# A two-layer decoder on eight cores: whole-tile score maxima, reordered attention bodies, and an opening with earlier context keys, ScalarE masks, a first norm by logarithm and two DMA queues

## The chip, the cores and the metric

The kernel runs on all 8 cores of one Trainium2 chip. The batch of 32 sequences is split: each core takes 4 sequences of 64 tokens, and the cores don't talk to each other. The metric is the device time of the slowest core in microseconds (us). Engines: PE is TensorE (matrix products, results in PSUM), DVE is VectorE, ACT is ScalarE, POOL is GpSimd, SP is the engine that here only issues DMAs. Each works through its own list of instructions in order, and they wait for one another by semaphores.

## The reference

The model dimension is 128, with 16 heads of 8. Every sublayer adds its input and is followed by a layer norm (no weights, eps 1e-5).

```python
# layer 0
A: y = x + linear_attention(x)       # phi = elu + 1 on q and k; q, k, v by W_qkv; no output projection used
B: y = x + attention(q of x, k and v of ctx; causal)         # softmax, 16 heads
C: y = x + sum of 2 shared experts / 2 + top-2 of 4 routed experts (ReLU, 512 wide)
# layer 1
D: y = x + attention(x with rotary positions; causal)
E: y = x + attention(q of x, k and v of ctx; relative bias, key mask)
F: y = x + router weight * one expert (GELU, 512 wide)       # softmax router over 8, the last expert
# after each of A..F: layernorm(y) = (y - mean) / sqrt(var + 1e-5)
```

(How the kernel reads each sublayer; the six norms are numbered 0 to 5 in it.)

## The kernel before, in words

A core holds N = 256 tokens as T = 2 tiles of 128 (two sequences each). Everything stays on the chip between the loads at the start and the two stores at the end. Stages follow each other: linear attention (A), attention B, experts C, attention D, attention E, expert F. Nothing plans the order: each engine's list is written out by hand, and semaphores tie the lists together. An instruction whose semaphore is late holds up everything behind it on its engine.

*Loads.* SP issues nearly all of them, in this order (lines 268 to 289): xT, then after POOL's memset of `row` the biases `row` (one partition, 3.5 KB), the rest of `pa` (identity, masks, q weights of A), the context ctxT, the first part of `pb` (key and value weights of B), x, the rest of `pb`, the key mask in two DMAs, and then weights of experts, `pc`, b2 and rel. ACT issues only the first part of `pa` (line 641).

*Opening on PE* (`lin_project` and what follows). Seven matmuls on zeros fill the time until data is there (`keep_busy`; such fills stand in many places). Four bias products need `row` (L309, L311), then come k, v (L316, L319) and q (L323). `lin_state`, three fills, `lin_out`, then `project_context` for B and for E: keys into columns 256 to 511 of a bank, and sixteen small products for the values; ACT may read the keys only after the values too. Then `turn_x(0, 0)` (a transpose of the normed x), the causal mask as a product, the q projection, and the scores: tile 0 half 0, project tile 1, tile 0 half 1, mask, tile 1 half 0, mask, tile 1 half 1.

*A norm* is `collect` (bn_stats), `variance` (bn_aggr) on DVE, a `deviation`, and `normalize` on DVE. The deviation is either Ln and Exp on ACT (norms in `BY_LOG`, now 1, 2, 3) or a power on POOL, for which DVE adds eps first (norms 0, 4, 5).

*Masked keys of B.* The heads' keys are laid out by eight products of the keys with a mask column (`mask_keys_B`): three on ACT (L667), five on DVE (L924).

*An attention body.* There are two tiles and, per tile, two halves of eight heads, each with its own PSUM bank of 128x512 scores. DVE takes for each half the maximum over 64 keys (`maximum`, L944) and subtracts it (`shift`, L958); ACT exponentiates (L718); PE transposes the probabilities (`turn_probs`, L429); ACT, or DVE for tile 1 half 0, copies them out (`take_probsT`); PE multiplies by the values (`attend`, L438); DVE divides (`divide_heads`); PE transposes (`turn_heads`, L445); ACT copies (`take_headsT`); PE adds the residual (`open_out`) and projects (`project_out`, L449); the norm follows. After D, the scores of E start inside D's body, on banks that ACT and DVE filled with the relative bias (`seed`).

*The end.* F's router is a softmax over 8: DVE's `router_shift` (L1026, L1028), a power on POOL (L1164), DVE's `router_weight`. DVE does each step for both tiles before the next step; then norm 5 by POOL's power, and two stores.

Of the kernel before, what the change touches and what calls it, by code (L numbers as in the profile page):

```python
# [34 lines left out]
BY_LOG = (1, 2, 3)  # L35
# [9 lines left out]
KEYS_B_ACT, KEYS_B_DVE = range(0, 3), range(3, 8)  # L45
# [51 lines left out]
def normed(n, t):  # L97

    return n * T + t + 1


def build(nc, x, xT_in, ctxT_in, pack_a, pack_b, pack_c, rows, w_experts, b2_rows, rel_table, key_mask, out):
    with ExitStack() as ctx:
# [73 lines left out]
        ps_s = [[bank(f"ps_s{t}{i}") for i in range(HALVES)] for t in range(T)]  # L177
# [21 lines left out]
        s_context_mm, s_kT, s_vBE = names("context_mm", "kT", "vBE")  # L199
# [8 lines left out]
        s_eps, s_log = names("eps", "log_var")  # L208
# [87 lines left out]
        def _(pe):  # L296
# [47 lines left out]
            def project_context(i, n):  # L344
# [3 lines left out]
                pe.matmul(ps_s[1][i][:, N:2 * N], W(f"{n}_wk"), ctxT[:], start=True, stop=True)  # L348
# [83 lines left out]
            def attend(lay, t, half):  # L432
                pe.wait_ge(s_probsT[half], lay.tile(t))
                if lay is not LAYER_D:
                    pe.wait_ge(s_vBE, (lay is LAYER_E) + 1)
# [22 lines left out]
            def attention_body(lay, following=None):  # L458
# [11 lines left out]
                turn_heads(lay, 0)  # L470
                open_out(lay, 0)
                turn_probs(lay, 1, 1)
# [4 lines left out]
                if following:  # L477
                    turn_x(n, 0)
                    turn_heads(lay, 1)
                else:  # L480
                    turn_heads(lay, 1)
                    turn_x(n, 0)
                open_out(lay, 1)
                keep_busy(ps_t[0], 1)
                if following:
                    project(following, 0)
                    project_out(lay, 1)
                    scores(following, 0, 0)
                    scores(following, 0, 1)
                    keep_busy(ps_t[0], 2)  # L490
                    turn_x(n, 1)
                    project(following, 1)
                    for half in range(HALVES):
                        scores(following, 1, half)
                else:
                    if lay is LAYER_E:
                        gate(1, 0)
                    project_out(lay, 1)
# [141 lines left out]
        def _(act):  # L640
# [105 lines left out]
            def attention_body(lay, following=None):  # L746
                exponentiate(lay, 0, 0)
                if following:
                    seed(0, 0)
# [584 lines left out]
```

## Time and profile before

| what | value |
|---|---|
| median of 3 runs | 97.58 us (97.43 to 97.63) |
| the profiled execution's own time | 97.58 us |
| its span, slowest core (core 1) | 95.4 us |
| spans of the 8 cores | 94.1 to 95.4 us |
| PE busy | 83.9 us (88%), 698 matmuls |
| DVE busy | 50.3 us (53%) |
| ACT busy | 47.6 us (50%) |
| POOL busy | 23.2 us (24%) |

How to read it: the span runs from the first to the last instruction of a core. A busy PE is not a PE at its peak, and part of its work is fills. "L429" is line 429 of the kernel. In a timeline row the first number is the start, the second how long the group lasted from its first to its last instruction, then engine, line, operation, output <- inputs and count; what stands in brackets is how long the engine had been idle before it, and what released it. Engines written SPq, ACTq issue DMAs. An fp32 matmul appears as two records.

### The profile page before, as it was taken

How to read it: one execution, taken by the hardware profiler on the slowest of the kernel's cores; microseconds unless marked ns; L12 is line 12 of the kernel's file. 1: busy time of each engine (PE TensorE's matmuls, PEld its weight loads, DVE VectorE, ACT ScalarE, POOL GpSimd, SP SyncE). 2: the span in 40 equal slices, each digit the busy share in tenths (PEclk: the TensorE clock that was granted, in tenths of full speed). 3: DMA queues.
4: the chain of work that ended last, by engine and by line, in shares of the span. 5: the costliest groups of instructions: out<-in, count | busy, mean ns of one | idle time of the engine just before them, and what ended most of it. 6: DMA issues, size and time to landing. Idle time of an engine off the chain costs nothing.

```text
span 95.4 us, 1874 instructions; the slowest of 8 cores (94.1 to 95.4 us)
## 1 busy us (share of the span) xinstructions
PE 83.9 (88%) x698; PEld 59.7 (63%) x698; DVE 50.3 (53%) x164; ACT 47.6 (50%) x122; POOL 23.2 (24%) x31
## 2 busy tenths in 40 slices
PE   6998988999999899999999999999895999998400
PEld 2693633247768699999999783467541488586300
DVE  0207892992633039802204665996639676353671
ACT  5033075828446645545552448896562485554200
POOL 7310065000019700000000027980000000129440
PEclk9999999999999999999999999999999999999985
DMA  2899999999800000000000000000000000000001
GB/s 36 163 254 295 254 304 330 304 312 227 227 31 7 0 0 3 0 0 0 7 0 0 0 0 0 0 7 0 0 0 0 0 7 0 0 0 0 0 0 55
DMA packets 3049, 6.73 MB, mean 71 GB/s; under 512 B 353, under 2 KB 1633, under 8 KB 3042
## 3 DMA queue, kind: packets, MB, share of 16 engines
q1 hardware_dynamic: 2754, 6.44, 24.5%
q10 hardware_dynamic: 288, 0.20, 0.7%
q8 instruction: 5, 0.08, 0.3%
q14 instruction: 2, 0.02, 0.1%
HBM read 6.50 MB, written 0.13 MB: 70 GB/s over the span
## 4 chain that ended last, share of the span: by engine, by line
PE 67%; DVE 17%; POOL 5%; issue 5%; ACT 4%; POOLq 1%; ACTq 0%
PE ps_s L537 9%; PE ps_s L415 8%; PE ps_s L553 6%; PE ps_m L438 6%; PE ps_s L300 4%; PE ps_t L429 4%; PE ps_m L553 4%; POOL g_exp L1164 3%; PE ps_m L300 3%; DVE x_new L917 2%; DVE row_max L944 2%; PE ps_s L528 2%; DVE heads L886 2%; PE ps_t L553 2%; PE ps_m L372 2%
## 5 line engine op out<-in xcount | busy, mean ns | idle before, releaser
L743 ACT ACTIVATE shifted<-ps_s,pc 128x256 f32<-128x256 f32 (+1 forms) x36 | 14.5, 425 | 11.7 <-PE ps_s L537 8.0
L537 PE MATMUL ps_s<-xT,w_ff 128*128 128x256 f32 x40 | 11.9, 380 | 0.0
L944 DVE TENSOR_REDUCE row_max<-ps_s 128x8 f32<-128x512 f32 x12 | 8.2, 686 | 4.2 <-PE ps_s L415 4.2
L1147 POOL TENSOR_TENSOR rstd<-var_eps,minus_half 128x1 f32<-128x1 f32 x6 | 3.4, 568 | 25.7 <-DVE var_eps L899 25.6
L958 DVE TENSOR_TENSOR shifted<-ps_s,row_max 128x512 f32<-128x512 f32 x12 | 8.3, 691 | 0.4
L553 PE MATMUL ps_s<-w_ff,shifted 128*128 128x128 f32 x48 | 8.1, 281 | 0.1
L553 PEld LDWEIGHTS ps_s<-w_ff,shifted 128*128 128x128 f32 x48 | 7.4, 191 | 1.0 <-ACT shifted L743 0.5
L1189 POOL TENSOR_TENSOR k_heads_D<-qkT,pa 128x512 f32<-128x512 f32 x2 | 2.1, 1050 | 24.4 <-DVE qkT L939 24.4
L718 ACT ACTIVATE probs<-shifted 128x512 f32<-128x512 f32 x12 | 7.2, 629 | 1.0 <-DVE shifted L958 0.8
L429 PE MATMUL ps_t<-pa,probs 128*128 128x128 f32 x48 | 7.5, 278 | 0.2 <-ACT probs L718 0.2
L1198 POOL TENSOR_TENSOR rel_keys<-rel,key_neg 128x1024 f32<-128x1024 f32 x2 | 4.6, 2346 | 12.0 <-DMA rel<-in_rel_table 12.0
L723 ACT COPY probsT<-ps_t 128x512 f32<-128x512 f32 x9 | 5.3, 587 | 4.4 <-PE ps_t L429 4.3
L415 PE MATMUL ps_s<-k_heads_B,qT 64*64 64x512 f32 x32 | 6.7, 613 | 0.8 <-ACT qT L704 0.4
L429 PEld LDWEIGHTS ps_t<-pa,probs 128*128 128x128 f32 x48 | 5.5, 140 | 2.1 <-ACT probs L718 1.2
L300 PE MATMUL ps_s<-nothing 128*128 128x512 bf16 x14 | 5.4, 506 | 0.9 <-POOL nothing L1202 0.9
L537 PEld LDWEIGHTS ps_s<-xT,w_ff 128*128 128x128 f32 x40 | 6.1, 192 | 0.0
L528 PE MATMUL ps_s<-xT,w_ff 128*128 128x128 f32 x32 | 5.3, 287 | 0.4 <-issue 0.4
L553 PEld LDWEIGHTS ps_m<-w_ff,shifted 128*128 128x128 f32 x32 | 4.8, 191 | 0.4
L553 PE MATMUL ps_m<-w_ff,shifted 128*128 128x128 f32 x32 | 4.9, 274 | 0.0
L528 PEld LDWEIGHTS ps_s<-xT,w_ff 128*128 128x128 f32 x32 | 4.2, 191 | 1.0 <-issue 0.6
L300 PE MATMUL ps_m<-nothing 128*128 128x512 bf16 x15 | 4.7, 381 | 0.0
L553 PE MATMUL ps_t<-w_ff,shifted 128*128 128x128 f32 x32 | 4.6, 283 | 0.1
(175 smaller groups left out, 155.4 us busy)
## 6 DMA issues: line engine op xcount, KB each, us to landing
w_ff<-in_w_experts SPq DMA_DIRECT2D x7, 512.0 KB, 12.2
pc<-in_pack_c SPq DMA_DIRECT2D x1, 605.0 KB, 9.4
rel<-in_rel_table SPq DMA_DIRECT2D x2, 256.0 KB, 15.5
b<-in_b_rows SPq DMA_DIRECT2D x1, 448.0 KB, 15.8
pb<-in_pack_b SPq DMA_DIRECT2D x1, 289.5 KB, 5.0
pa<-in_pack_a SPq DMA_DIRECT2D x1, 204.5 KB, 3.8
pb<-in_pack_b SPq DMA_DIRECT2D x1, 128.5 KB, 4.2
xT<-in_xT SPq DMA_DIRECT2D x1, 128.0 KB, 2.7
```

The source lines that it names most:

```text
L300: pe.matmul(bank_[:], nothing[:].broadcast_to([P, P]), nothing[:].broadcast_to([P, 512]), start=True, stop=True)
L415: mm = pe.matmul(ps_s[t][half][batch(b), :], q[rows_, batch(b)], k_heads[lay.name][rows_, t * BT + b, :, :], start=False, stop=True, skip_ ...
L429: mm = pe.transpose(ps_t[half][:, i * P:(i + 1) * P], probs[:, t, first:first + 2, :], ident)
L438: mm = pe.matmul(ps_m[t][batch(b), i * 2 * HV:(i + 1) * 2 * HV], probsT[:, t, i, batch(b)], v_heads[lay.name][:, t * BT + b, i, :], start= ...
L528: pe.matmul(h_bank[j % 3][:, tok(t)], w1(expert(f, 0), j), xT[:, 1 + 3 * f, tok(t)], start=True, stop=True).then_inc(s_mm1, 1)
L537: pe.matmul(h_bank[j % 3][:, 0:N], w1(e, j % FB), xT[:, 1 + 3 * f, :], start=True, stop=True)\
L553: pe.matmul(acc_bank[group][t][:, t * D:(t + 1) * D], h[:, (f * C_BLOCKS + j) % RING, tok(t)], w2(e, j % FB), start=first and (t == 0 or g ...
L718: act.activation(probs[:, t, some, :], shifted[:, t, some, :], ACT.Exp, scale=HD**-0.5 if lay is not LAYER_E else 1.0).then_inc(s_exp, 1)
L723: act.copy(probsT[:, t, half * PAIRS:(half + 1) * PAIRS, :], ps_t[half][:])\
L743: act.activation(h[:, k % RING, some], h_bank[j % 3][:, some], ACT.Relu if f == 0 else ACT.Gelu, bias=W("C_b1" if f == 0 else "F_b1")[:, j ...
L944: dve.tensor_reduce(row_max[:, t, half * HH:(half + 1) * HH], ps_s[t][half][:].rearrange("p (h k) -> p h k", k=S), AX.X, ALU.max).then_inc ...
L958: dve.tensor_tensor(shifted[:, t, some, :], ps_s[t][half][:].rearrange("p (h k) -> p h k", k=S), row_max[:, t, some].unsqueeze(2).broadcas ...
```

## The change

Constants: norm 0 goes by logarithm (`BY_LOG = (0, 1, 2, 3)`), and so does tile 1 of norm 5 (`LAST = (5, 1)`), by its own semaphore. ACT masks five keys of B, DVE three.

Loads: ACT issues ctxT and the first part of `pb` behind its own; SP issues the rest of `pa` ahead of the wait for POOL's memset and ahead of `row`.

Opening: the keys of the context are projected apart from the values, for B between `lin_state` and `lin_out`, and each of the two has a semaphore of its own. ACT takes the keys, masks four, does deviation(0, 0), masks the fifth, does deviation(0, 1), then takes xT. DVE, no longer ACT, takes B's values. Scores of both halves of a tile of B stand side by side on PE.

Bodies: one maximum per tile over both banks (now one PSUM tensor) in place of one per half; order of PE, ACT and DVE changed at the places that the diff shows; in D, divide_heads(1) goes ahead of the first normalize; in E, project_out(1) goes ahead of the gate and router_shift(0) ahead of the second statistics; take_q(E, 1) stands behind the first exponential. F goes tile by tile on DVE.

```diff
-BY_LOG = (1, 2, 3)
+BY_LOG = (0, 1, 2, 3)
+LAST = (5, 1)
-KEYS_B_ACT, KEYS_B_DVE = range(0, 3), range(3, 8)
+KEYS_B_ACT, KEYS_B_DVE = range(0, 5), range(5, 8)
...
+        ps_s_tile = [ctx.enter_context(nc.psum_tensor(f"ps_s{t}", [P, HALVES * 512], F32)) for t in range(T)]
+        ps_s = [[ps_s_tile[t][:, i * 512:(i + 1) * 512] for i in range(HALVES)] for t in range(T)]
...
             sp.dma_start(xT_0[:], xT_in).then_inc(s_xT_in, 16)
+            sp.dma_start(pa[:, FIRST_A:], pack_a[:, FIRST_A:]).then_inc(s_pa, 16)
             sp.wait_ge(s_row_zero, 1)
             sp.dma_start(row[0:1, :], rows).then_inc(s_rows, 16)
-            sp.dma_start(pa[:, FIRST_A:], pack_a[:, FIRST_A:]).then_inc(s_pa, 16)
-            sp.dma_start(ctxT[:], ctxT_in).then_inc(s_ctx_in, 16)
-            sp.dma_start(pb[:, 0:FIRST_B], pack_b[:, 0:FIRST_B]).then_inc(s_pb_first, 16)
...
-                keep_busy(ps_m[0], 2)
+                if lay is not LAYER_E:
+                    keep_busy(ps_m[0], 2 if lay is LAYER_B else 3)
                 turn_probs(lay, 0, 0)
-                keep_busy(ps_m[1], 2)
+                keep_busy(ps_m[1], 1)
...
                 turn_heads(lay, 0)
+                turn_probs(lay, 1, 1)
                 open_out(lay, 0)
-                turn_probs(lay, 1, 1)
...
+                turn_heads(lay, 1)
                 open_out(lay, 1)
+                turn_x(n, 0)
+                project_out(lay, 1)
...
-            keep_busy(ps_s[1][1], 3)
+            project_context_keys(0, "B")
+            keep_busy(ps_s[1][1], 1)
             for t in range(T):
                 lin_out(t)
-            project_context(0, "B")
-            project_context(1, "E")
-            keep_busy(ps_s[0][0], 2)
+            project_context_values(0, "B")
+            project_context_keys(1, "E")
+            project_context_values(1, "E")
             pe.wait_ge(s_const, 1)
+            masks(LAYER_B, 0)
+            keep_busy(ps_t[0], 1)
             turn_x(0, 0)
-            masks(LAYER_B, 0)
...
             scores(LAYER_B, 0, 0)
+            scores(LAYER_B, 0, 1)
             project(LAYER_B, 1)
-            scores(LAYER_B, 0, 1)
...
+            for half in range(HALVES):
+                scores(LAYER_B, 1, half)
...
             act.dma_start(pa[:, 0:FIRST_A], pack_a[:, 0:FIRST_A]).then_inc(s_pa_first, 16)
+            act.dma_start(ctxT[:], ctxT_in).then_inc(s_ctx_in, 16)
+            act.dma_start(pb[:, 0:FIRST_B], pack_b[:, 0:FIRST_B]).then_inc(s_pb_first, 16)
...
             take_context()
+            mask_keys_B(KEYS_B_ACT[0:4])
+            deviation(0, 0)
+            mask_keys_B(KEYS_B_ACT[4:])
+            deviation(0, 1)
             take_xT(0, 0)
             take_q(LAYER_B, 0)
             take_xT(0, 1)
-            take_values_B()
+            take_context_E()
             take_q(LAYER_B, 1)
-            take_context_E()
...
                 exponentiate(lay, 0, 0)
-                if following:
-                    seed(0, 0)
+                if lay is LAYER_E:
+                    take_q(LAYER_E, 1)
...
             feed_forward(1)
+            act.preload_act_table_set("natural_log_exp_and_others")
+            deviation(*LAST)
...
+            def maximum(lay, t):
+                dve.wait_ge(s_scores, lay.unit(t, 1))
+                dve.tensor_reduce(row_max[:, t, :], ps_s_tile[t][:].rearrange("p (h k) -> p h k", k=S), AX.X, ALU.max)\
+                    .then_inc(s_max, 1)
...
                 for t in range(T):
+                    maximum(lay, t)
                     for half in range(HALVES):
-                        if lay is not LAYER_E or t + half:
-                            maximum(lay, t, half)
                         shift(lay, t, half)
...
+                divide_heads(1, lay)
+                normalize(n, 0, y_sum[0])
...
+                if lay is LAYER_E:
+                    router_shift(0)
...
             collect(0, 0, y_A[:, 0, :])
+            variance(0, 0)
+            lin_divide(1)
             lin_residual(1)
-            variance(0, 0)
             dve.wait_ge(s_y_A, 2)
             collect(0, 1, y_A[:, 1, :])
+            normalize(0, 0, y_A[:, 0, :])
             variance(0, 1)
             mask_keys_B(KEYS_B_DVE[0:2])
-            normalize(0, 0, y_A[:, 0, :])
-            mask_keys_B(KEYS_B_DVE[2:3])
             normalize(0, 1, y_A[:, 1, :])
-            mask_keys_B(KEYS_B_DVE[3:])
+            mask_keys_B(KEYS_B_DVE[2:])
+            take_values_B()
...
-                for t in range(T):
-                    deviation(0, t)
...
-            for t in range(T):
-                deviation(5, t)
+            deviation(5, 0)
```

## Rows read from the trace of the kernel before

**Rows 1.** The cores: span and mean granted TensorE clock.
```profile
core 0: 94.1 us, clock 0.992
core 1: 95.4 us, clock 0.983
```
**Rows 2.** The page: the chain that ended last, by engine.
```profile
PE 67%; DVE 17%; POOL 5%; issue 5%; ACT 4%; POOLq 1%; ACTq 0%
```
**Rows 3.** The timeline of core 1, 0 to 26 us: start, duration, what.
```profile
0.73 0.37 SPq L268 DMA_DIRECT2D xT<-in_xT  x1
...
1.63 0.29 SPq L270 DMA_DIRECT2D row<-in_rows  x1
...
1.96 0.35 SPq L271 DMA_DIRECT2D pa<-in_pack_a  x1
...
3.41 1.19 PEld L309 LDWEIGHTS ps_t<-row 128*128 128x128 f32 x4 [0.28 <-DMA row<-in_rows]
3.84 1.06 PE L309 MATMUL ps_t<-row 128*128 128x128 f32 x4
```
**Rows 4.** DMA issues: KB each, median us from issue to landing.
```profile
pa<-in_pack_a SPq DMA_DIRECT2D x1, 204.5 KB, 3.8
...
mask_in<-in_key_mask SPq DMA_DIRECT2D x2, 32.0 KB, 4.1
```
**Rows 5.** The chain in order of time, core 1: start, length, what.
```profile
4.04 0.85 PE ps_t L309 x4
...
5.75 0.85 PE ps_t L316 x4
6.61 0.63 PE ps_s L319 x4
```
**Rows 6.** The timeline of core 5, from 3 us.
```profile
3.74 0.61 PE L309 MATMUL ps_t<-row 128*128 128x128 f32 x4
```
**Rows 7.** The timeline of core 1, the first norm.
```profile
12.33 1.31 ACT L667 ACTIVATE k_heads_B<-kT_B,pa 128x256 f32<-128x256 f32 x3
...
13.28 0.34 DVE L917 TENSOR_SCALAR x_new<-y_A,mean_var,rstd 128x128 f32<-128x128 f32 x1
...
14.10 0.27 ACT L697 COPY xT<-ps_m 128x128 f32<-128x128 f32 x1 [0.46 <-PE ps_m L357]
```
**Rows 8.** The timeline of core 1, layer B.
```profile
15.36 1.08 PE L415 MATMUL ps_s<-k_heads_B,qT 64*64 64x512 f32 x4 [0.35 <-ACT qT L702]
...
16.49 0.69 DVE L944 TENSOR_REDUCE row_max<-ps_s 128x8 f32<-128x512 f32 x1 [1.83 <-PE ps_s L415]
...
19.44 1.08 PE L415 MATMUL ps_s<-k_heads_B,qT 64*64 64x512 f32 x4
...
21.29 0.69 DVE L958 TENSOR_TENSOR shifted<-ps_s,row_max 128x512 f32<-128x512 f32 x1
...
22.88 1.15 ACT L718 ACTIVATE probs<-shifted 128x512 f32<-128x512 f32 x2
...
24.37 0.33 PE L445 MATMUL ps_m<-pa,heads 128*128 128x128 f32 x1
```
**Rows 9.** The timeline of core 1, the scores of layer E.
```profile
70.19 1.19 PE L415 MATMUL ps_s<-k_heads_B,qT 64*64 64x512 f32 x8
...
73.90 1.19 PE L415 MATMUL ps_s<-k_heads_B,qT 64*64 64x512 f32 x8 [0.36 <-ACT qT L704]
```
**Rows 10.** The timeline of core 1: a deviation on ACT, then the end.
```profile
53.36 0.29 ACT L691 ACTIVATE log_var<-mean_var,eps 128x1 f32<-128x1 f32 x1 [2.23 <-DVE mean_var L908]
...
53.69 0.20 ACT L693 ACTIVATE rstd<-log_var 128x1 f32<-128x1 f32 x1
...
85.40 0.16 DVE L1026 TENSOR_REDUCE g_max<-ps_m 128x1 f32<-128x8 f32 x1
...
85.96 3.35 POOL L1164 TENSOR_TENSOR g_exp<-base_e,g_shifted 128x8 f32<-128x8 f32 x2 [0.93 <-DVE g_shifted L1028]
...
92.42 0.59 POOL L1147 TENSOR_TENSOR rstd<-var_eps,minus_half 128x1 f32<-128x1 f32 x1 [0.45 <-DVE var_eps L899]
...
93.05 0.35 DVE L917 TENSOR_SCALAR x_new<-y_F,mean_var,rstd 128x128 f32<-128x128 f32 x1 [0.45 <-POOL rstd L1147]
```

More of the change, by code:

```diff
@@ L342, in lin_out, with project_context_keys, project_context_values @@
                 mm.then_inc(s_lin_out, 1)
-            def project_context(i, n):
+            def project_context_keys(i, n):
                 pe.wait_ge(s_ctx_in, 16)
                 pe.wait_ge(s_pb_first if n == "B" else s_pb, 16)
-                pe.matmul(ps_s[1][i][:, N:2 * N], W(f"{n}_wk"), ctxT[:], start=True, stop=True)
+                if n == "B":
+                    pe.wait_ge(s_v_lin, 1)
+                pe.matmul(ps_s[1][i][:, N:2 * N], W(f"{n}_wk"), ctxT[:], start=True, stop=True)\
+                    .then_inc(s_context_keys, 1)
+            def project_context_values(i, n):
+                if n == "B":
+                    pe.wait_ge(s_kT, 1)
                 for b in range(BC):
@@ L691, in deviation @@
                 act.activation(log_var[:, t, :], mean_var[:, t, 1:2], ACT.Ln, bias=eps[:]).then_inc(s_log, 1)
-                act.wait_ge(s_log, (n - BY_LOG[0]) * T + t + 1)
-                act.activation(rstd[:, t, :], log_var[:, t, :], ACT.Exp, scale=-0.5).then_inc(s_rstd, 1)
+                if (n, t) == LAST:
+                    act.wait_ge(s_log, len(BY_LOG) * T + 1)
+                else:
+                    act.wait_ge(s_log, (n - BY_LOG[0]) * T + t + 1)
+                act.activation(rstd[:, t, :], log_var[:, t, :], ACT.Exp, scale=-0.5)\
+                    .then_inc(s_rstd_last if (n, t) == LAST else s_rstd, 1)
             def take_xT(n, t):
@@ L763, in attention_body @@
                     deviation(lay.norm + 1, 0)
+                take_headsT(lay, 1)
+                take_xT(lay.norm + 1, 0)
                 if following:
-                    take_xT(lay.norm + 1, 0)
-                take_headsT(lay, 1)
-                if not following:
-                    take_xT(lay.norm + 1, 0)
-                if following:
+                    seed(1, 1)
                     take_q(following, 0)
-                    seed(1, 1)
-                if not following:
+                else:
                     act.wait_ge(s_pc, 16)
-                    for j in range(2):
+                    for j in range(3):
                         activate(lay is LAYER_E, j, t=0)
@@ L778, in attention_body @@
                 if not following:
-                    for j in range(2, HALF_BLOCKS):
-                        activate(lay is LAYER_E, j, t=0)
+                    activate(lay is LAYER_E, 3, t=0)
                 take_xT(lay.norm + 1, 1)
-                if following:
-                    take_q(following, 1)
             def take_gate():
@@ L927, in mask_keys_B, with take_values_B @@
                     last.then_inc(s_kh["B"], 1)
+            def take_values_B():
+                dve.wait_ge(s_context_mm, 1)
+                for odd in range(2):
+                    rows_ = slice(odd * S, (odd + 1) * S)
+                    last = dve.tensor_copy(v_heads["B"][rows_, :, :, odd * HV:odd * HV + HD],
+                                           ps_s[1][0][rows_, 0:N].rearrange("p (b i m) -> p b i m", b=BC, m=HD))
+                last.then_inc(s_vB, 1)
             def rope_products(t, i):
@@ L954, in shift @@
             def shift(lay, t, half):
-                dve.wait_ge(s_max, lay.unit(t, half))
+                dve.wait_ge(s_max, lay.tile(t))
                 some = slice(half * HH, (half + 1) * HH)
@@ L989, in attention_body @@
                 variance(n, 1)
-                if lay is LAYER_D:
-                    maximum(LAYER_E, 0, 0)
                 normalize(n, 1, y_sum[1])
@@ L1090, in feed_forward_F @@
                     variance(5, t)
-                for t in range(T):
                     normalize(5, t, y_F[:, t, :])
```

67 lines of the change are left out of this document (25 added, 42 removed).

## The prediction

> **What bounds the kernel now.** I read the cores first. The profiled execution took 97.58 us, which is also the median of the three runs; its span on the slowest core is 95.4 us, so 2.2 us lie around it, and my sum starts at 97.58. Cores 0 and 1 do the same work, yet core 1 is 1.3 us longer [rows 1]. The chain that ended last gives TensorE (PE) two thirds [rows 2], but most of that is the expert stage (31.6 to 52.4 us), where PE never stops and no line changes. So the change can only gain ahead of it, in the opening and layer B, and behind it, in layers D and E and the last norm. There the chain is made of handovers between PE, DVE and ACT, and the timeline has to be read row by row.
>
> The opening of core 1: PE fills until 4.04, does the bias matmuls of `row` (L309 first, 0.85 for its four), and then the first products [rows 5]. `row` is asked for at 1.63 and is there at 3.4, so PE never lacks it [rows 3]. The four L309 matmuls take 1.06 here and 0.61 on core 5: core 1 is then at the lower clock level (1.2 GHz) and core 5 at the upper (2.4) [rows 3, 6]. Core 1 reaches the upper level within L319, near 6.9. This is the 1.3 us between the cores, and the time of the kernel is that of its unluckiest core.
>
> **The change, part by part.**
>
> *The order of SP's DMAs* (the term that speaks against the change). SP now issues `pa`'s rest right behind xT, at 0.73 + 0.37 = 1.10, not at 1.96, and `row` behind it at 1.63 as before [rows 3]. The trace says that a small transfer waits for the large ones ahead of it: mask_in, 32 KB, took 4.1 us, while `row`, which had only xT ahead, took 1.8 [rows 3, 4]. `pa`'s rest took 3.8 us to land [rows 4], so it lands at about 4.9, and `row` with it. PE wants `row` at 4.04: it waits 0.86. The lower bound is 0 (`row` overtakes), the upper 1.7 (`pa` lands no earlier than its present 5.76, as ctxT and pb's first part now move beside it on ACT's queue). I take 0.86. The Trainium skill, "DMA: Bandwidth & Descriptors", section "Queues, rings and completion order", says that each DMA engine consumes a queue's descriptors in ring order; by that `row` waits, and by overtaking it would not, and the sum would be 1.3 lower. The mask_in row agrees with the rule.
>
> *The clock behind that wait.* PE now stands still for 0.86 us before the clock has risen on core 1. If the rise comes at 6.9 all the same, L316 and L319 (0.85 and 0.63 now [rows 5]) run mostly at the upper level, and 0.45 comes back. If it is put off, L319 takes 0.85 (+0.2) and L323 about 0.4 more; part of this hides beside DVE's chain, and I take +0.4, with bounds of -0.45 and +0.9 (low until the attention's state is used). On both cores of the rows the rise came during unbroken PE work, so I lean to "put off". The skill, "TensorE: Matmul & The Clock Gate", section "Part 1: The HAM clock gate", says that the gate is set by how busy PE has recently been. A wait ahead of the rise would by that rule hold the clock low; without it the 0.45 comes back and the sum would be 0.85 lower. Opening together: +1.3, between 0 and +2.6.
>
> *ACT's two more DMA issues* (about 0.4 each, as on SP) push its table load from 1.2 to 2.0. It ends by 3.3, and the first exponential comes after 6: nothing. SP's later issues leave some 1.2 us earlier; the weights are wanted after 26 us: nothing. The fills cut from PE (three to one, two to one) stand where PE waits anyway: nothing, as the key projection takes their place.
>
> *First norm by logarithm, keys early.* On DVE, variance(0,0) now stands ahead of lin_divide(1). From the y_A of tile 0, done at 11.35, the statistics (0.28) and aggregate (0.18) end at 11.9. ACT has kT_B by 9.9 instead of 12.2 and four masks at 0.43 each [rows 7] by 11.7, so it is free: Ln 0.29 and Exp 0.20 [rows 10] give 12.5, and the normalize starts at 12.7, not 13.28 [rows 7]. But ACT's deviation(0,1) stands ahead of take_xT(0,0) and ends only at 13.7. So xT starts at 13.76 and not at 14.10 [rows 7]: a gain of 0.34. If the key projection came as late as now, ACT's five masks (2.15) would end 1 us after 13.28 and be the next wait.
>
> *Score order in layer B.* Now the two halves of a tile are apart: L415 takes 1.08 per half, with a projection or a mask between, and the last starts at 19.44 [rows 8]. Put side by side, as in layer E, eight take 1.19 [rows 9]. After: tile 0's scores 15.02 to 16.2, project 16.14, masks 16.56 and 16.88, tile 1's scores 17.2 to 18.4. The values of B on DVE (two copies, 0.8) are done by 15.2, those of E and kT_E on ACT by 16.4: hidden. PE is thus free 2.1 us earlier, and what is late next is DVE. Whole-tile maximum: no row has 128x1024. Twice 0.69 [rows 8] is 1.38 and the upper bound; with the fixed part counted once, as the 128x1 reduction of 0.16 shows [rows 10], it is 1.22; half of 1.38 is the lower. I take 1.22. Maximum 16.26 to 17.48, shifts to 18.20 and 18.80, maximum to 19.95, shifts to 20.67 and 21.28. Today the last ends at 21.98 [rows 8], only 0.7 later. But today ACT exponentiates tile 1 from 22.88 [rows 8], since it stands behind tile 0's probsT copies, which wait for PE. After: exponentials of tile 0 end at 18.86 and 19.46, PE turns them at 18.9 and 19.5, ACT copies to 20.12 and 20.74, attend ends 21.4, tile 1's exponentials end 21.4 and 22.0. turn_heads(0) starts at 22.07, not 24.37 [rows 8]: a gain of 2.3, which holds the 0.34 above. The rest of B has the same handovers: deviation(1,1) behind three activations costs 0.1 to 0.2, and putting open_out behind turn_probs(1,1) gives as much. Layer B: -2.3; bounds -0.7 (last shift alone) and -2.6. PE-bound experts carry it on unchanged.
>
> *Layers D and E.* The whole-tile maximum makes the first exponential 0.5 later and the last shift 0.2 earlier per tile. In E, take_q(E,1) stands behind exponentiate(E,0,0), so tile 1's scores start at about 74.2, not 73.90 [rows 9], although x_new(3,1) is 1.3 earlier (divide_heads and normalize no longer stand behind a maximum). Followed through: E's turn_heads(0) is 0.3 earlier, its second attend 0.5. project_out(1) now runs ahead of gate(1,0), router_shift(0) ahead of the second statistics: the router's first power begins at about 84.7 (85.96 now), the second, 1.68 later at present [rows 10], at 86.97 (87.6 now), and they no longer bound. DVE then goes tile by tile. From 86.95: weight of tile 0 1.05, y_F, statistics, aggregate, variance 1.16, the power on POOL 0.6, normalize 0.3, weight of tile 1 1.0, y_F to aggregate 0.99, Ln and Exp 0.57 against POOL's 0.59 [rows 10]. Last normalize: 92.62, now 93.05 [rows 10]. That is -0.4, bounds +0.2 and -1.0. The extra table load (1.28) runs on ACT from 88.2 and is hidden by 2.5 us.
>
> Sum: 97.58 + 1.3 - 2.3 - 0.4 = **96.2**.
>
> **Rivals.**
> *A, the opening costs nothing much.* `row` overtakes, or the clock rises at 6.9 and repays half the wait. For it: core 1's rise does not depend on `row`. Against it: mask_in's landing. Cost 0 to 0.4: 94.9 to 95.3, say 95.1.
> *B, the other side: layer B gains only at the last shift.* ACT and DVE serve each other through PE's fixed order; if tile 0's copies (behind turn_probs) hold tile 1's exponentials as they do now, only the 0.7 of the last shift is left. 97.58 + 1.3 - 0.7 - 0.4 = 97.8, slower. It decides if tile 1's first exponential starts later than 22.4 less the opening's delay; for it stands that it is 1.5 behind its shift today, against it that PE's 20.52 there comes from the scores alone [rows 8].
> *C, the opening at its worst.* `row` at 5.76 and a low clock to the end of the first attention: +2.6 for +1.3, 97.5, within 0.2 of no change.
> *D, the tail gives nothing.* The serial tile-by-tile order eats the router's gain: 96.6.
>
> **Chances.** Forecast 0.45 (own range 95.7 to 96.8), A 0.26, B 0.10, C 0.07, D 0.12. A measurement of this kernel can tell about 0.2% (0.2 us) from no change. Faster: forecast, A, D and a little of C, 0.85; same 0.05; slower 0.10. The range leaves out B's end and the lowest of A: 94.9 to 97.4.
>
> **What would show it.** PE's L309 waiting for the DMA of `row` until 4.9 (right) or starting at about 3.8 (A). L316 at 1.06 for four and L323 long on the slowest core (clock put off). turn_heads(0) of layer B 1.0 earlier than 24.37 (2.3 less 1.3); at 23.7 or before without the wait, rival A would show 22.1 to 22.5, and rival B 25. A whole-tile maximum of 1.2. In the end ACT's Ln and Exp behind a table load that is long done. The forecast is wrong if the maximum takes over 1.4, if take_xT(0,0) waits for more than deviation(0,1), or if the experts' stage is not the same 20.8 us.

## The result: slightly slower, with the profile after

The changed kernel takes 98.11 us (median; single runs 96.69 to 98.82), the kernel before on the same chip 97.53. The ratio is 1.0038, with a 95% interval of 1.0022 to 1.0054: slower by 0.4% (0.6% by the medians), where 96.2 and a gain of 1.4% were forecast. Ratios, here and below, leave out each kernel's slow runs, in which one die is over 1% longer than the other at a lower clock or the time is over 1.5% above the kernel's fastest, so a median over all runs can lie beside its ratio. The profiled execution took 98.1 us, 1.8 of it around a span of 96.3.

The cores come first again, as in [rows 1].

```profile
core 0: 91.9 us, clock 0.988
...
core 2: 96.3 us, clock 0.975
```

Before, the eight cores lay between 94.1 and 95.4. Now the fastest has gained 2.2 us and the slowest has lost 0.9. The program and its work are the same on each, so the change made the work shorter and the luck of a core more expensive. The page's chain of the slowest core, by engine (compare [rows 2]), has an item that was not there:

```profile
PE 62%; DVE 17%; ACT 6%; DMA 4%; issue 4%; POOL 3%; POOLq 1%; ACTq 0%; DVEq 0%
```

The 4% are one DMA, the 3.5 KB of `row`. Next the timeline of core 2, the slowest, after the change (columns as in [rows 3]):

```profile
1.17 0.41 SPq L272 DMA_DIRECT2D pa<-in_pack_a  x1
...
1.64 0.32 SPq L274 DMA_DIRECT2D row<-in_rows  x1
...
5.54 1.22 PE L310 MATMUL ps_t<-row 128*128 128x128 f32 x4 [1.49 <-DMA row<-in_rows]
...
7.40 1.06 PE L317 MATMUL ps_t<-pa,xT 128*128 128x128 f32 x4
...
11.75 0.81 PE L341 MATMUL ps_m<-state,phi_q 128*64 128x144 f32 x8
...
17.00 1.19 PE L424 MATMUL ps_s<-k_heads_B,qT 64*64 64x512 f32 x8 [0.35 <-ACT qT L716]
18.23 1.22 DVE L970 TENSOR_REDUCE row_max<-ps_s 128x16 f32<-128x1024 f32 x1 [0.85 <-PE ps_s L424]
...
22.72 1.17 ACT L732 ACTIVATE probs<-shifted 128x512 f32<-128x512 f32 x2
24.21 0.33 PE L454 MATMUL ps_m<-pa,heads 128*128 128x128 f32 x1
...
69.97 1.19 PE L424 MATMUL ps_s<-k_heads_B,qT 64*64 64x512 f32 x8
...
73.18 0.63 ACT L732 ACTIVATE probs<-shifted 128x512 f32<-128x512 f32 x1 [1.46 <-DVE shifted L984]
...
74.01 1.75 PE L424 MATMUL ps_s<-k_heads_B,qT 64*64 64x512 f32 x8 [1.54 <-ACT qT L718]
75.69 1.11 PE L438 MATMUL ps_t<-pa,probs 128*128 128x128 f32 x4
...
80.08 0.33 PE L454 MATMUL ps_m<-pa,heads 128*128 128x128 f32 x1
...
91.14 0.35 DVE L934 TENSOR_SCALAR x_new<-y_F,mean_var,rstd 128x128 f32<-128x128 f32 x1 [0.67 <-POOL rstd L1165]
91.40 0.15 DVE L1055 TENSOR_REDUCE g_sum<-g_exp 128x1 f32<-128x8 f32 x1
...
93.98 0.35 DVE L934 TENSOR_SCALAR x_new<-y_F,mean_var,rstd 128x128 f32<-128x128 f32 x1 [0.66 <-ACT rstd L706]
```

And the same places on core 0, which was lucky:

```profile
4.48 0.71 PE L310 MATMUL ps_t<-row 128*128 128x128 f32 x4 [0.43 <-DMA row<-in_rows]
...
5.47 0.61 PE L317 MATMUL ps_t<-pa,xT 128*128 128x128 f32 x4
...
8.97 0.81 PE L341 MATMUL ps_m<-state,phi_q 128*64 128x144 f32 x8
...
21.42 0.33 PE L454 MATMUL ps_m<-pa,heads 128*128 128x128 f32 x1
...
71.22 1.19 PE L424 MATMUL ps_s<-k_heads_B,qT 64*64 64x512 f32 x8 [1.54 <-ACT qT L718]
72.34 0.66 PE L438 MATMUL ps_t<-pa,probs 128*128 128x128 f32 x4
...
75.66 0.33 PE L454 MATMUL ps_m<-pa,heads 128*128 128x128 f32 x1
```

One row of the kernel before, core 1, was not shown yet, `lin_out`:

```profile
9.66 0.81 PE L340 MATMUL ps_m<-state,phi_q 128*64 128x144 f32 x8
```

Now each stretch is a difference. Numbers without a row above are rows of the same timelines.

| stretch | before, core 1 | after, core 2 | after minus before |
|---|---|---|---|
| start to `lin_out` | 9.66 | 11.75 | +2.09 |
| to B's turn_heads(0) | 24.37 | 24.21 | -2.25 |
| to the first product of D | 52.24 | 52.08 | 0.0 |
| to E's scores of tile 0 | 70.19 | 69.97 | -0.06 |
| to E's turn_heads(0) | 78.95 | 80.08 | +1.35 |
| to the last normalize | 93.05 | 93.98 | -0.20 |

The sum is +0.93, and the span grew by 0.9. The two plus signs are about the wait for `row` and PE's clock behind it, and about PE's clock in layer E. In the opening the four products of L317 take 1.06 on core 2 and 0.61 on core 0, which is the lower (1.2 GHz) and the upper level (2.4 GHz). `row` reached core 2's PE 1.06 us later than core 0's (5.54 and 4.48), but `lin_out` comes 2.78 later (11.75 and 8.97): the other 1.72 arise behind it, where core 2's products run at the lower level. In layer E all eight cores wait 1.54 for take_q(E, 1), and on core 2 (and core 1) the eight score products behind that wait take 1.75, not 1.19, and the four turns behind them 1.11, not 0.66. The view of stretches says the same for core 2 (the granted clock is the last number but two):

```profile
72.00:76.00 4.00, 2.46 (x13) 0.70 (x13) 1.91 (x4) 1.31 (x3) 0.00 (x0) 0.81 0.00 0
76.00:80.00 4.00, 3.98 (x46) 3.05 (x44) 2.83 (x5) 2.22 (x4) 0.00 (x0) 0.76 0.02 4
```

A mean of 0.81 and 0.76 means that the clock stood at half for part of both stretches; on core 0 both have 1.00. From E's first scores to its turn_heads(0) core 2 needs 10.11 us and core 0 8.48 (67.18 to 75.66): the fall costs 1.63. The kernel before never waited so long there (0.36 [rows 9]) and shows no fall.

### The profile page after: what moved, and what is told of

Its sections match the earlier page's. It is cut to its first block, busy times and chain, and to the rows that moved or that the text cites. A ratio compares the mean times of both kernels' runs of the same rounds, so it can differ in the third digit from the quotient of the medians.

```text
span 96.3 us, 1855 instructions; the slowest of 8 cores (91.9 to 96.3 us)
## 1 busy us (share of the span) xinstructions
PE 82.2 (85%) x689; PEld 59.6 (62%) x689; DVE 49.7 (52%) x155; ACT 50.4 (52%) x129; POOL 21.3 (22%) x28
## 4 chain that ended last, share of the span: by engine, by line
PE 62%; DVE 17%; ACT 6%; DMA 4%; issue 4%; POOL 3%; POOLq 1%; ACTq 0%; DVEq 0%
PE ps_s L543 9%; PE ps_m L447 7%; PE ps_s L559 6%; PE ps_t L438 6%; PE ps_s L424 5%; DMA row<-in_rows 4%; DVE row_max L970 4%; PE ps_m L559 4%; PE ps_t L559 3%; PE ps_s L534 3%; PE ps_m L458 2%; DVE shifted L984 2%; ACT probs L732 2%; DVE heads L900 2%; POOL g_exp L1180 2%
## 5 line engine op out<-in xcount | busy, mean ns | idle before, releaser
L970 DVE TENSOR_REDUCE row_max<-ps_s 128x16 f32<-128x1024 f32 x6 | 7.3, 1220 | 4.1 <-PE ps_s L424 4.1
L438 PE MATMUL ps_t<-pa,probs 128*128 128x128 f32 x48 | 8.4, 303 | 0.5 <-ACT probs L732 0.4
L438 PEld LDWEIGHTS ps_t<-pa,probs 128*128 128x128 f32 x48 | 6.0, 154 | 3.4 <-issue 1.6
L984 DVE TENSOR_TENSOR shifted<-ps_s,row_max 128x512 f32<-128x512 f32 x12 | 7.7, 685 | 0.2
L424 PE MATMUL ps_s<-k_heads_B,qT 64*64 64x512 f32 x32 | 5.3, 677 | 2.1 <-ACT qT L718 1.5
L1165 POOL TENSOR_TENSOR rstd<-var_eps,minus_half 128x1 f32<-128x1 f32 x3 | 1.7, 564 | 21.5 <-DVE var_eps L913 21.5
L701 ACT ACTIVATE log_var<-mean_var,eps 128x1 f32<-128x1 f32 x9 | 2.6, 293 | 5.9 <-DVE mean_var L909 3.6
L301 PE MATMUL ps_s<-nothing 128*128 128x512 bf16 x10 | 4.3, 555 | 0.9 <-POOL nothing L1218 0.9
```

The lines of the kernel that those rows point to most:

```text
L424: mm = pe.matmul(ps_s[t][half][batch(b), :], q[rows_, batch(b)], k_heads[lay.name][rows_, t * BT + b, :, :], start=False, stop=True, skip_ ...
L438: mm = pe.transpose(ps_t[half][:, i * P:(i + 1) * P], probs[:, t, first:first + 2, :], ident)
L970: dve.tensor_reduce(row_max[:, t, :], ps_s_tile[t][:].rearrange("p (h k) -> p h k", k=S), AX.X, ALU.max)\
L984: dve.tensor_tensor(shifted[:, t, some, :], ps_s[t][half][:].rearrange("p (h k) -> p h k", k=S), row_max[:, t, some].unsqueeze(2).broadcas ...
```

## The experiments

My theory after the result: (1) `row`, now behind `pa`'s rest, comes so late that PE stands still and its clock rises late, on the unluckiest core; (2) take_q(E, 1) behind exponentiate(E, 0, 0) makes PE stand still for 1.5 us in layer E, and on some cores the clock falls; (3) everything else does what was forecast. The rival: the reordered bodies or the maximum cost time themselves.

**Load order alone, on the changed kernel.**

```diff
+            sp.wait_ge(s_row_zero, 1)
+            sp.dma_start(row[0:1, :], rows).then_inc(s_rows, 16)
             sp.dma_start(pa[:, FIRST_A:], pack_a[:, FIRST_A:]).then_inc(s_pa, 16)
-            sp.wait_ge(s_row_zero, 1)
-            sp.dma_start(row[0:1, :], rows).then_inc(s_rows, 16)
```

> The changed kernel with one thing undone: SP issues `row` ahead of the rest of `pa` again (ctxT and the first part of pb stay on ACT's queue). Theory W (the opening's loss is `row` waiting behind pa's rest, and the clock that stays low behind that wait): PE's first bias product starts at about 3.8 with no wait for the DMA of `row`, the clock rises by 6.9 us on every core instead of up to 9.7, and the slowest core's opening is 2 us shorter. A low-clock stretch in layer E may remain on some cores (about 1.3 us), so 96.0 to 96.8 us against 97.5 before and 98.1 changed. Rival (the new order of the bodies or the early keys cost the time, and the wait would only have hidden them): 97.6 or more, with the scores of layer B no earlier than 15.3.

Measured: 96.22 us, ratio to before 0.987 (0.984 to 0.991). `row` is now there at 3.6 to 4.4 on all cores. That is still later than in the kernel before, where it was there by 3.4 to 3.5 on seven cores and by 4.0 on the eighth: ctxT and the first part of `pb` are still on ACT's queue here. The same execution is a clean test of (2), because cores 5 and 3 run alike up to the wait. Timeline of core 5:

```profile
72.31 1.19 PE L424 MATMUL ps_s<-k_heads_B,qT 64*64 64x512 f32 x8 [1.54 <-ACT qT L718]
...
76.75 0.33 PE L454 MATMUL ps_m<-pa,heads 128*128 128x128 f32 x1
```

and of core 3:

```profile
72.05 2.08 PE L424 MATMUL ps_s<-k_heads_B,qT 64*64 64x512 f32 x8 [1.54 <-ACT qT L718]
...
78.11 0.33 PE L454 MATMUL ps_m<-pa,heads 128*128 128x128 f32 x1
```

Core 3 is 0.26 ahead at the scores and 1.36 behind at turn_heads(0): the same wait, 1.62 lost by the clock alone.

**The wait for `row` covered by fills.** `START_FILL = 7` becomes 11 on the changed kernel, loads as changed.

> The changed kernel with eleven opening fills on PE in place of seven, so that PE works through most of its wait for `row` (until about 5.6). Separates the wait from the clock behind it. Theory W: `row` still lands at 4.8 to 5.5 and the bias products start no earlier, but the clock rises by 6.9 on every core; on the core with the late rise that is worth 1.0 to 1.3 us, so 97.0 to 97.4 us. Rival (the clock's rise has nothing to do with the wait): the latest rise stays near 9.7 and the time at 98.1 or above.

Measured: 96.18 us, ratio 0.985 (0.980 to 0.990), better than expected. PE now reaches the products between 4.65 and 5.87, later than with `row` first, but seven of the eight cores do L310's four in 0.60 to 0.73, the upper level, and all eight do L317's four in 0.61: the fills had already brought the clock up. Core 6, for one:

```profile
5.66 0.71 PE L310 MATMUL ps_t<-row 128*128 128x128 f32 x4 [0.60 <-DMA row<-in_rows]
...
6.66 0.61 PE L317 MATMUL ps_t<-pa,xT 128*128 128x128 f32 x4
```

What I had priced mostly as a wait is mostly clock. Layer E's wait is untouched in this version, and behind it the clock fell on four of the eight cores (10.0 to 10.1 from E's first scores to turn_heads(0), against 8.48 on the others).

**take_q(E, 1) back behind D's last take_xT**, where it stands in the kernel before; loads as changed.

```diff
                 exponentiate(lay, 0, 0)
-                if lay is LAYER_E:
-                    take_q(LAYER_E, 1)
                 exponentiate(lay, 0, 1)
...
                 take_xT(lay.norm + 1, 1)
+                if following:
+                    take_q(following, 1)
```

> The changed kernel with ACT's take_q(E, 1) back at the end of layer D's body, ahead of the first exponential of E. Theory Q (tile 1's scores of E wait for ACT, which waits for DVE's whole-tile maximum and first shift; PE is idle for about 1.5 us there, and on some cores its clock then falls for 3.4 us): those scores start at about 72.5 instead of 74.0, no clock drop between 70 and 80 us on any core, the last shift of E about 1.5 us earlier and the whole 1 to 2 us shorter on the cores that had the drop: 96.2 to 97.2 us. Rival (DVE is the bound in E, and ACT's order hides behind it): under 0.3 us, 97.8 to 98.2, and the drop stays.

Measured: 95.59 us, ratio 0.983 (0.979 to 0.986), better than expected; no core's clock falls in E. With E out of the way, this run is the cleanest look at the opening. Timeline of core 7, the slowest (span 94.4):

```profile
6.01 1.22 PE L310 MATMUL ps_t<-row 128*128 128x128 f32 x4 [1.96 <-DMA row<-in_rows]
...
7.87 1.06 PE L317 MATMUL ps_t<-pa,xT 128*128 128x128 f32 x4
```

and of core 5 (span 91.6):

```profile
5.49 0.71 PE L310 MATMUL ps_t<-row 128*128 128x128 f32 x4 [1.44 <-DMA row<-in_rows]
...
6.49 0.61 PE L317 MATMUL ps_t<-pa,xT 128*128 128x128 f32 x4
```

`row` is 0.52 later on core 7, and the core ends 2.8 later. Core 1 has `row` earlier than core 5 (5.16), its L310 takes 1.23, and it ends at 92.9, 1.3 behind. So of a late `row` the wait is the smaller part, and whether the clock comes up soon behind it the larger, and the length of the wait alone doesn't decide that.

**Both together.**

> Both: `row` ahead of pa's rest and take_q(E, 1) at the end of D's body. Theories W and Q together, if they add up: no core with a rise later than 6.9 and none with a drop in E, so the slowest core's span about 92.5 to 93.3 and the time 94.6 to 95.5 us. If they overlap (the time is the slowest core's, and one core's loss hides the other's) it is still below both single ones. Rival (something else bounds, as the tail): no better than the better single one.

Measured: 93.52 us, ratio 0.962 (0.958 to 0.965), again better than expected. The two edits alone had brought 1.9 and 2.5 by the medians, together 4.6 (by the ratios 1.6, 2.1 and 4.1): they add, if not exactly, which speaks for two separate causes. The rival is out: the reordered bodies and the whole-tile maxima are all still in this version, and it is 4.0 faster than the kernel before. Moving take_q has two effects. In every core E is shorter, as this timeline (core 3 of this version) shows against core 0 of the changed kernel:

```profile
68.01 1.19 PE L424 MATMUL ps_s<-k_heads_B,qT 64*64 64x512 f32 x8
...
70.66 1.19 PE L424 MATMUL ps_s<-k_heads_B,qT 64*64 64x512 f32 x8
...
75.22 0.33 PE L454 MATMUL ps_m<-pa,heads 128*128 128x128 f32 x1
```

7.21 from the first scores to turn_heads(0), against 8.48: 1.27 on every core. And the unlucky cores keep their 1.6 of clock.

**The wait in E kept, but filled.** `row` first, take_q(E, 1) where the change has it, and `keep_busy(ps_t[0], 7)` for 1 behind project(E, 1).

> The changed kernel with `row` first, and seven fills in place of one behind project(E, 1) on PE; take_q(E, 1) stays behind the first exponential, so the scores of E's tile 1 wait as long as they did (until about 74.0 in the frame of the changed kernel). It separates the clock drop in E from the wait. Theory Q in two parts (a drop worth 1.3 us on the cores that have it, and a wait worth about 1): no drop between 70 and 80 us on any core, the time 95.2 to 95.6 us, against 96.2 with `row` first alone and 93.5 with take_q moved. Rival (the drop comes whatever fills PE, or costs nothing): 96.0 to 96.4.

Measured: 96.01 us, ratio 0.976 (0.972 to 0.981). By its time this experiment decides nothing: the median is above the 95.2 to 95.6 that my theory gave and inside the rival's range, and the ratio rests on three of the six runs (94.58, 94.82 and 95.78). The rows decide. Core 3:

```profile
72.39 1.19 PE L424 MATMUL ps_s<-k_heads_B,qT 64*64 64x512 f32 x8 [0.23 <-ACT qT L718]
```

PE's wait at the scores is 0.23 where it was 1.54, tile 1's scores and turn_heads(0) come when they did (4.05 and 8.48 behind tile 0's scores), and no core's clock falls in E, where it fell on nine of the 24 cores of the three profiled executions with the wait unfilled. This separates the two effects: the fills save the clock, and only the move saves the 1.27. What kept the time up in the profiled execution is the opening: core 4 had `row` at 5.21 even with `row` first, and ended 1.4 behind the next.

**The load change alone, on the kernel before.**

```diff
             sp.dma_start(xT_0[:], xT_in).then_inc(s_xT_in, 16)
+            sp.dma_start(pa[:, FIRST_A:], pack_a[:, FIRST_A:]).then_inc(s_pa, 16)
             sp.wait_ge(s_row_zero, 1)
             sp.dma_start(row[0:1, :], rows).then_inc(s_rows, 16)
-            sp.dma_start(pa[:, FIRST_A:], pack_a[:, FIRST_A:]).then_inc(s_pa, 16)
-            sp.dma_start(ctxT[:], ctxT_in).then_inc(s_ctx_in, 16)
-            sp.dma_start(pb[:, 0:FIRST_B], pack_b[:, 0:FIRST_B]).then_inc(s_pb_first, 16)
...
             act.dma_start(pa[:, 0:FIRST_A], pack_a[:, 0:FIRST_A]).then_inc(s_pa_first, 16)
+            act.dma_start(ctxT[:], ctxT_in).then_inc(s_ctx_in, 16)
+            act.dma_start(pb[:, 0:FIRST_B], pack_b[:, 0:FIRST_B]).then_inc(s_pb_first, 16)
```

> The kernel before with the change of the loads alone: SP issues pa's rest ahead of `row`, and ctxT and the first part of pb move to ACT's queue; nothing else is touched. Theory W (the loads' order alone makes the opening late): PE waits for `row` until 4.3 to 6.0, the clock of some core rises only at 8.4 to 10, its layer B comes about 2 us later, and the time is 98.8 to 99.6 us against 97.5. Rival (the early context and pa pay the wait back: PE waited for pa on the cores with the early rise): within 0.3 us of 97.5.

Measured: 99.93 us, ratio 1.027 (1.023 to 1.030), so +2.6 against 97.36 on that chip, more than any theory gave. Timeline of core 4, the slowest (97.2):

```profile
5.25 1.23 PE L307 MATMUL ps_t<-row 128*128 128x128 f32 x4 [1.20 <-DMA row<-in_rows]
...
7.12 1.06 PE L314 MATMUL ps_t<-pa,xT 128*128 128x128 f32 x4
```

The loads alone turn the kernel before into a clearly slower one, with the same picture as in the changed kernel. The edit has two parts, `row` behind `pa`'s rest and two DMAs moved to ACT's queue, and no run has the second part alone on the kernel before. The versions with `row` first show what is left with it: over the 48 cores of their six profiled executions with seven fills at the start, `row` was there at 3.6 to 5.3, later than 4.01, the latest of the kernel before, on 20 of them. So the second queue is likely to delay `row` too; that is argued and not shown.

**`row` on ACT's queue instead** (behind the first part of `pa`; SP issues `pa`'s rest at 1.2; take_q moved).

> take_q(E, 1) at the end of D's body, and `row` issued from ACT behind the first part of pa (ACT waits for the memset), while SP issues pa's rest at 1.1 us. Theory W: `row` has only 128 KB ahead of it on its queue and lands by 3.4 to 4.2, pa's rest at 4.9 or earlier, and ctxT about 0.4 later, still in time: 93.1 to 93.6 us, at or a little under the version with `row` first on SP (93.5), since cores with an early clock no longer wait for pa before the q projection. Rival (it is the load on the shared DMA engines that delays `row`, not its place in the queue): `row` at 4.5 to 5.5 and 95 us or more.

Measured: 95.05 us, ratio 0.978 (0.975 to 0.981), missed by 1.5. The time is the one that the rival gave, but not by its way: `row` comes at 3.9 to 4.9, hardly later than the 3.8 to 4.7 with `row` first on SP's queue, and no core's L317 is at the lower level (1.06). `pa`'s rest lands early, 2.9 to 3.8 us after its issue. What is late is ctxT, 5.5 to 6.6 us after its issue where the version with both edits has 2.6 to 3.4, and PE waits for it at the key products ahead of `lin_out`. Core 1:

```profile
9.61 0.67 PE L349 MATMUL ps_s<-ctxT,pb 128*128 128x256 f32 x2 [1.25 <-DMA ctxT<-in_ctxT]
```

Seven of the eight cores of the version with both edits reach `lin_out` at 9.1 to 9.8, the eight here at 9.7 to 10.4. That makes some 0.5 of the 1.5. The profiled execution is the fastest of the five (93.95); the others have cores at 93.0 to 93.6, which no trace shows, so the rest stays open.

**The scores of B in the order of before**, on the version with both edits.

> The version with `row` first and take_q(E, 1) at the end of D's body, and layer B's scores in the order of before: half 0, project, half 1 of tile 0, then mask and scores of each half of tile 1. The maxima still take whole tiles. Theory S (the scores side by side give layer B most of its 2.3 us): each separate half costs PE about 1.0 more, so tile 1's scores end 1 to 1.5 later, the maximum of tile 0 starts 1.4 later, and the time is 94.6 to 95.4 us against 93.5. Rival B of the prediction (only DVE's last shift counts, and PE's order of scores is hidden behind it): within 0.5 of 93.5.

Measured: 100.12 us, ratio 1.028 (1.024 to 1.032), 6.6 us slower than the version it was made from, where 1.1 to 1.9 were expected. Cores with a steady clock lost some 1.6 (93.1 against 91.5), and that is what the order is worth by itself. Core 2 of the profiled execution ended at 97.9; its timeline in layer B:

```profile
15.17 1.08 PE L424 MATMUL ps_s<-k_heads_B,qT 64*64 64x512 f32 x4 [0.35 <-ACT qT L716]
...
16.68 1.97 PE L424 MATMUL ps_s<-k_heads_B,qT 64*64 64x512 f32 x4
...
21.57 1.97 PE L424 MATMUL ps_s<-k_heads_B,qT 64*64 64x512 f32 x4
```

PE is at the lower level from 16.7 at the latest to about 26.7, though it was hardly idle ahead of that (its waits since 12.4 were 0.17, 0.54 and 0.35). What made the clock fall isn't settled; it was no long wait. In the other runs up to seven of the eight cores were near 97.5.

**One maximum per half again**, on the version with both edits.

> The version with row first and take_q(E, 1) moved back (93.5 us), but with one maximum per half of a tile, as before the change, in B, D and E. My theory: the whole-tile maximum (1.22 in the trace against 2 x 0.69) brings the last shift of a tile 0.16 forward and the first exponential 0.53 back, and what is late next is the last exponential, so splitting it costs 0 to 0.5: 93.5 to 94.0. Rival: the first exponential is what PE's first turn_probs waits for, in all six tiles, and the halves gain there: 92.9 to 93.3. If it goes over 94.5, as with the split scores, some core must show a stretch at the lower clock in an attention body.

Measured: 94.88 us, ratio 0.973 (0.970 to 0.976), slower by 1.4, outside what I gave either side. But on core 3 of its profiled execution E's scores to turn_heads(0) take 7.24 (67.42 to 74.66), against 7.21 with the whole-tile maximum, and its undisturbed cores span 90.9 to 92.0 against 90.8 to 91.5. On such cores the whole-tile maximum is worth 0 to 0.5. The 1.4 are single cores at 92.8 to 93.1 in each of its four runs, where the version with whole tiles had such a core in one run of six. In the profiled one that core had `row` at 5.05, a late clock in the opening and none in an attention body; whether the others had, and whether the halves have a part in it, stays open.

**Nine fills at the start** (`START_FILL = 9`, on the version with both edits).

> The version with row first and take_q(E, 1) moved back (93.5 us), with nine fills at PE's start for seven. Theory 1 (PE standing still ahead of the clock's rise is what makes a core late): row landed at 3.6 to 4.7 there, and the core with 4.7 rose at 8.7; with fills until about 4.8 no core waits for row, all rise by 7.7, the slowest core is within 0.6 of the fastest; the time is 93.5 to 94.1, since the opening's products start 0.8 later and run partly at the upper level. Rival (the rise doesn't depend on that wait): all cores are 0.8 later, 94.3.

Measured: 93.58 us, ratio 0.960 (0.957 to 0.964): no faster, but all eight cores within 0.9 (90.8 to 91.7), no core waits for `row` with more than the fills hide, apart from one (`row` at 4.94), and every one of the four runs lies between 93.48 and 93.77. The fills delay L310 from 3.84 to 4.70 and the end by at most 0.3.

**Norm 5 of tile 0 behind tile 1's statistics**, on the version with both edits.

```diff
                     variance(5, t)
+                for t in range(T):
                     normalize(5, t, y_F[:, t, :])
```

> The version with row first and take_q(E, 1) moved back (93.5 us), with DVE's normalize of norm 5's tile 0 put behind tile 1's statistics, beside its own Ln and Exp. In the traces DVE stands 0.67 waiting for POOL's power of tile 0 and then takes 0.35 for it before it may weigh tile 1, whose power on POOL is done by then. Theory: tile 1's chain starts 1.0 earlier, its normalize is put back by nothing (tile 0's fits into the 0.66 that it waits), so 92.5 to 92.7. Rival (the last normalize is bound by the second expert product or by POOL): 93.3 to 93.5.

Measured: 94.00 us (single runs 92.83 to 95.07), ratio 0.955 (0.950 to 0.961) from two of the four runs, which is 93.1 us beside 97.45. That is in neither range, so the time doesn't show the gain; the rows of the cores do. DVE of core 0:

```profile
87.20 0.15 DVE L1055 TENSOR_REDUCE g_sum<-g_exp 128x1 f32<-128x8 f32 x1
...
89.77 0.35 DVE L934 TENSOR_SCALAR x_new<-y_F,mean_var,rstd 128x128 f32<-128x128 f32 x1 [0.43 <-ACT rstd L706]
```

In the changed kernel the weight of tile 1 starts at 91.40, behind a wait of 0.67 for POOL and a normalize of 0.35; here it follows tile 0's variance at once. Six of its cores span 89.7 to 90.6 (mean 90.3; without the edit seven with a mean of 91.3). Core 5 of the same execution shows the price of `row` first, a late `pa`:

```profile
6.09 0.61 PE L320 MATMUL ps_s<-pa,xT 128*128 128x128 f32 x4
8.84 1.06 PE L324 MATMUL ps_m<-xT,pa 128*128 128x256 f32 x2 [2.13 <-DMA pa<-in_pack_a]
```

Its clock had risen, PE waited 2.13, and the products behind it run at the lower level again (1.06 against 0.70 or less): 93.3 for the core.

**All together, with nine fills.**

> All that helped together: row first, take_q(E, 1) moved back, nine fills at the start, normalize of norm 5's tile 0 behind tile 1's statistics. The tail's gain (0.9 on every core, cores at 90.5 without the fills) and the narrower spread of the cores with nine fills (90.8 to 91.7) should add: 92.5 to 92.9, and fewer runs above 93.5 than without the fills. If the fills only delay, as their slower cores without a late row show (0 to 0.3), it is 93.0 to 93.3.

Measured: 92.77 us (92.38 to 93.82), ratio 0.954 (0.949 to 0.958), as expected, and the fastest version here by its median: 4.7 us less than the kernel before, 5.3 less than the changed one, 0.8 less than the version with nine fills and the old place of that normalize (93.58). Its cores lie between 90.0 and 90.6:

```profile
core 0: 90.6 us, clock 0.992
core 1: 90.0 us, clock 0.984
```

Two of its six runs still had cores near 92, at a clock of 0.969.

## Why the prediction was wrong, step by step

*The wait for `row`: right on the slowest core, mis-sized, and not the whole mechanism.* I took its landing from `pa`'s 3.8 us [rows 4] and got 4.9 and a wait of 0.86. Over the eight cores PE met it at 4.26 to 5.54, and the slowest core had a wait of 1.49. The row of the page is one core's; the time of the kernel asks for the latest of eight. The DMA issues of core 2 after the change (KB, us to landing):

```profile
pa<-in_pack_a SPq DMA_DIRECT2D x1, 204.5 KB, 4.3
pb<-in_pack_b ACTq DMA_DIRECT2D x1, 128.5 KB, 5.1
```

With 4.3 in place of 3.8, 1.17 + 4.3 gives 5.5, which is core 2's landing. On cores 4 and 5 the same sum gives 5.8 (`pa` took 4.6 there), and yet PE had `row` at 4.5: it does not always land with `pa`'s rest, and the prediction's choice between waiting and overtaking came out between the two. The Trainium skill, "DMA: Bandwidth & Descriptors", section "Queues, rings and completion order", says that each DMA engine takes turns between the queue rows that have work; by that, ctxT and `pb` on ACT's queue could take turns away from `pa`. The traces don't show it for `pa`: its rest took 3.3 to 4.4 us over the eight cores before and 3.3 to 4.6 after.

*The clock behind that wait: this step failed in size.* I took +0.4. Of the +2.09 to `lin_out`, 1.50 is the wait (4.04 to 5.54) and 0.59 the rest, by core 1 before, which was itself late in its rise. That looks near, but it hides what the runs showed: against a lucky core the clock is the larger part (1.72 of 2.78), and with the loads alone on the kernel before the price was +2.6, the upper bound and rival C's number. The opening came to +2.1 where +1.3 stood, 0.8 of the miss.

*ACT's queue, table load, keys early, first norm: right.* Taking the opening's 2.09 off, x_new starts at 12.71 (12.7 forecast), xT at 13.66 (13.76), the scores of tile 0 at 14.91 (15.02).

*Layer B: right.* -2.25 for -2.3, the whole-tile maximum 1.22 for 1.22. The trace rules out rival B (tile 1's exponentials 2.2 earlier than the opening's delay would put them). The experiment on the score order puts 1.6 on the order alone.

*Layers D and E: the sum was right, and a wait in it was not asked what it does to the clock.* Here is the step that failed most. The prediction put tile 1's scores at about 74.2, 4.0 behind tile 0's (4.04 here), and turn_heads(0) 0.3 earlier (0.28 on core 0, 8.48 for 8.76), counted a start 0.3 later than in [rows 9], and went on. But PE stands still for 1.54 there where it had 0.36, and on some core the clock falls: +1.63, a term that the sum did not have at all. I had asked what a wait does to the clock in the opening only, where it had not risen yet. The Trainium skill, "TensorE: Matmul & The Clock Gate", section "Part 1: The HAM clock gate", says that the gate follows how busy PE has recently been; that holds after the rise as well as before it, and the rows of cores 3 and 5 above, one falling and one not behind the same wait, agree with it only in part: the wait makes a fall possible, not certain. The same move also cost 1.27 on every core that the reordering had otherwise won, since the prediction compared it with the kernel before and not with the change without it.

*The tail: right in sum.* D -0.06, E -0.28 without the clock, the rest -0.20, together -0.54 for -0.4. Ln and Exp stand behind a table load that ended 2.5 earlier, as forecast. Rival D, that the tile-by-tile order eats the gain, was partly right: 0.8 to 1.0 lay in that order and came out with one moved instruction.

*The whole.* With the true sizes the terms are 97.58 + 2.09 - 2.25 - 0.54 + 1.63 = 98.5 from own time to own time; around the span there was 0.4 less, which makes 98.1. The forecast was 1.9 too low: 0.8 from the opening and 1.63 from layer E's clock, less 0.1 that the tail gave beyond its forecast and the 0.4 around the span. The experts' 20.6 us (20.8 in the prediction) did not move. A loss had a chance of 0.10 and stood for layer B's failure alone, because each cost was placed on one core, the one of the profile. The time is that of the latest of eight cores: what strikes two of them strikes the kernel.

## What to carry to other kernels

On eight cores, price each new wait of TensorE twice: its length, and the products behind it at the lower clock, and take the unluckiest core's draw for both. Put the smallest DMA that the first products need ahead of all large ones on its queue, and look at where the large ones, also those on the other queue, then land. An instruction moved between engines' lists should also be compared with the change without that move: here one moved call in layer E cost 2.7 us (96.22 to 93.52) of a change that, with `row` first, is worth 4.0 without it.

## What was unexpected of the hardware

- A transfer of 3.5 KB took 3.9 us from issue to use on core 2 and 2.6 to 4.4 on all cores of two executions with this order of loads (issued at 1.64, met by PE at 4.26 to 6.01). With only xT ahead on its queue and one load on the other it took 1.8 to 2.4 in the kernel before; with only xT ahead and three loads on the other, 2.0 to 3.7.
- What the opening's wait does to the clock is a draw. In the three profiled executions with `row` behind `pa` and seven fills, nine of 24 cores did L317's four at the lower level (1.06). Each of them had met `row` at 4.75 or later, but cores that met it at 5.49, 5.64 and 5.88 escaped. With eleven fills none of eight did.
- Behind one and the same wait of 1.54 us the clock fell on two of eight cores in one execution, on three in another and on four in a third.
- The clock can also fall while PE is hardly idle: with B's scores taken apart, 1.97 us for four products in place of 1.08, for some 10 us, on one to seven of the eight cores of a run. Its cause is open.
- A reduction over 128x1024 in two PSUM banks takes 1.22 us, two over 128x512 take 1.38 [rows 8]; in layer E that difference did not reach the end.
